# A transformer block with self and cross attention: one visit per pair for the value products, and all steps in a new order

## The edit

The list of steps is rewritten from the sixth line of steps on. The eight value products of a self pair and its denominators D stand in one block (pair 3 in 6 and 2, pair 5 in 4 and 4, with the second part behind the first scores of the next pair; D 7 between the fourth and fifth unit of pair 7, as before), where they stood in two blocks of four. All other steps are the same steps in another order, in the cross stage and in the feed-forward part too; banks, waits and the sums' assignment follow from the list by the same functions. The instructions and their number stay.

```diff
     do(("K", 0, 0), ("K_low", 0, 0), ("K_again", 0, 0), ("Q", 0), ("load", "qk", 4), ("turn", 1, 0), ("turn", 1, 1), ("V", 0, 0), ("h_low", 2))
     do(("V", 0, 1), ("h_low", 3), ("Q_low", 0), ("split", "qk", 1), ("fill", 1), ("X", 0, 0), ("K", 0, 1), ("X", 0, 1), ("X", 0, 4), ("V", 0, 2))
     do(("K_low", 0, 1), ("K_again", 0, 1), ("X", 0, 5), ("V", 0, 3), ("bias", 0), ("X", 0, 2), ("X", 0, 3), ("X", 0, 6), ("X", 0, 7), ("columns", 0))
...
-    do(("S", 2, 0), ("X", 3, 0), ("S", 2, 1), ("X", 3, 1), ("S", 2, 2), ("recip", 1), ("Y", 0), ("S", 2, 3), ("X", 3, 2), ("S", 2, 4), ("normalise", 1))
-    do(("o_high", 1), ("X", 3, 3), ("S", 2, 5), ("S", 2, 6), ("o_low", 1), ("X", 3, 4), ("S", 2, 7), ("V", 1, 6), ("X", 3, 5), ("K", 4, 0))
-    do(("X", 3, 6), ("X", 3, 7), ("columns", 3), ("move", 3), ("K_low", 4, 0), ("K_again", 4, 0), ("P", 2, 0), ("P", 2, 1), ("P", 2, 2), ("P", 2, 3))
-    do(("split", "qk", 5), ("split", "o", 3), ("Y", 1), ("load", "o", 6), ("Q", 4), ("Q_low", 4), ("K", 4, 1), ("K_low", 4, 1), ("K_again", 4, 1))
-    do(("load", "qk", 8), ("V", 1, 7), ("P", 2, 4), ("P", 2, 5), ("P", 2, 6), ("recip", 2), ("P", 2, 7), ("D", 2))
...
-    do(("S", 6, 0), ("X", 7, 0), ("S", 6, 1), ("X", 7, 1), ("D", 5), ("S", 6, 2), ("recip", 5), ("S", 6, 3), ("X", 7, 2), ("S", 6, 4), ("normalise", 5))
-    do(("o_high", 5), ("X", 7, 3), ("S", 6, 5), ("S", 6, 6), ("X", 7, 4), ("S", 6, 7), ("o_low", 5), ("X", 7, 5), ("X", 7, 6), ("X", 7, 7))
-    do(("columns", 7), ("move", 7), ("P", 6, 0), ("P", 6, 1), ("P", 6, 2), ("P", 6, 3), ("add", 6, 5), ("add", 6, 6), ("add", 6, 7), ("split", "qk", 9))
-    do(("split", "o", 7), ("Y", 5), ("load", "o", 10), ("split", "ff", 0), ("P", 6, 4), ("P", 6, 5), ("P", 6, 6), ("P", 6, 7))
...
-    do(("S", 7, 0), ("S", 7, 1), ("D", 6), ("S", 7, 2), ("recip", 6), ("S", 7, 3), ("S", 7, 4), ("normalise", 6), ("S", 7, 5), ("S", 7, 6))
-    do(("o_low", 6), ("S", 7, 7), ("table", "Sqrt"), ("o_high", 6), ("split", "ff", 1), ("P", 7, 0), ("P", 7, 1), ("P", 7, 2), ("P", 7, 3))
-    do(("D", 7), ("recip", 7), ("split", "qk", 10), ("split", "qk", 11), ("P", 7, 4), ("P", 7, 5), ("P", 7, 6), ("P", 7, 7), ("Y", 6), ("load", "o", 11))
...
-    do(("cross_X", 4, 0), ("cross_X", 4, 1), ("move", 12), ("Q", 13), ("Q_low", 13), ("o_high", 8), ("o_low", 8), ("split", "o", 10))
-    do(("cross_S", 2, 0), ("cross_S", 2, 1), ("split", "qk", 15), ("D", 9), ("recip", 9), ("cross_P", 1, 0), ("cross_P", 1, 1), ("normalise", 9))
-    do(("cross_X", 5, 0), ("cross_X", 5, 1), ("move", 13), ("Q_low", 14), ("Q", 14), ("Y", 8), ("load", "o", 13), ("o_high", 9), ("o_low", 9))
...
-    do(("o_high", 15), ("o_low", 15), ("Y", 14), ("Y", 15), ("split", "ff", 5), ("residual", 1), ("warm", 12, PV_BANK), ("root", 3), ("table", "Gelu"))
-    do(("centre", 3), ("bias", 2), ("turn_own", 1), ("h_low", 5), ("warm", 5, PV_BANK))
-    do(("ring", RING))
-    do(("gate", 0))
-    do(("gate", 1), ("linear", 0), ("hidden_high", 0), ("hidden_low", 0))
-    do(("gate", 2), ("linear", 1), ("hidden_high", 1), ("hidden_low", 1))
-    do(("gate", 3), ("linear", 2), ("hidden_high", 2), ("hidden_low", 2), ("down", 0))
-    do(("gate", 4), ("linear", 3), ("hidden_high", 3), ("hidden_low", 3), ("down", 1))
-    do(("gate", 5), ("linear", 4), ("hidden_high", 4), ("hidden_low", 4), ("down", 2))
-    do(("gate", 6), ("linear", 5), ("hidden_high", 5), ("hidden_low", 5), ("down", 3))
-    do(("gate", 7), ("linear", 6), ("hidden_high", 6), ("linear", 7), ("hidden_low", 6), ("hidden_high", 7), ("hidden_low", 7), ("down", 4))
-    do(("down", 5), ("down", 6), ("down", 7), ("residual", 2), ("store",))
+    do(("move", 0), ("K_low", 1, 0), ("table", "Exp"), ("load", "qk", 5), ("K_again", 1, 0), ("Q_low", 1), ("split", "wv", 1), ("split", "qk", 2))
+    do(("K", 1, 0), ("K_low", 1, 1), ("V", 0, 4), ("K_again", 1, 1), ("Q", 1), ("K", 1, 1))
+    do(("ring", RING), ("V", 0, 5))
...
+    do(("S", 0, 0), ("V", 0, 6), ("X", 1, 0), ("S", 0, 1), ("V", 0, 7), ("X", 1, 1), ("S", 0, 2), ("S", 0, 3), ("X", 1, 2), ("S", 0, 4), ("S", 0, 5))
+    do(("X", 1, 3), ("S", 0, 6), ("X", 1, 4), ("S", 0, 7), ("X", 1, 5), ("X", 1, 6), ("K", 2, 0), ("X", 1, 7), ("V", 1, 0), ("columns", 1))
+    do(("split", "o", 0), ("P", 0, 0), ("P", 0, 1), ("P", 0, 2), ("P", 0, 3), ("K_low", 2, 0), ("P", 0, 4), ("P", 0, 5), ("P", 0, 6), ("P", 0, 7))
+    do(("D", 0), ("Q_low", 2), ("move", 1), ("split", "ctx"), ("Q", 2), ("K_low", 2, 1))
+    do(("S", 1, 0), ("split", "qk", 3), ("split", "o", 1), ("K", 2, 1), ("V", 1, 1), ("V", 1, 2), ("K_again", 2, 0), ("X", 2, 0), ("S", 1, 1))
+    do(("X", 2, 1), ("S", 1, 2), ("recip", 0), ("S", 1, 3), ("S", 1, 4), ("normalise", 0), ("V", 1, 3), ("X", 2, 2), ("S", 1, 5), ("S", 1, 6))
+    do(("split", "qk", 4), ("X", 2, 3), ("X", 2, 4), ("X", 2, 5), ("X", 2, 6), ("X", 2, 7), ("K_low", 3, 0), ("S", 1, 7), ("o_high", 0), ("columns", 2))
+    do(("K_again", 2, 1), ("K_low", 3, 1), ("Q_low", 3), ("split", "o", 2), ("K", 3, 0), ("move", 2), ("load", "qk", 6), ("K_again", 3, 0))
+    do(("K", 3, 1), ("Q", 3), ("load", "o", 5), ("V", 1, 4), ("V", 1, 5), ("P", 1, 0), ("P", 1, 1), ("P", 1, 2), ("o_low", 0), ("K_again", 3, 1))
+    do(("P", 1, 3), ("P", 1, 4), ("P", 1, 5), ("P", 1, 6), ("P", 1, 7), ("D", 1), ("split", "qk", 5))
+    do(("S", 2, 0), ("S", 2, 1), ("S", 2, 2), ("X", 3, 0), ("X", 3, 1), ("Y", 0), ("recip", 1), ("S", 2, 3), ("X", 3, 2), ("S", 2, 4), ("load", "qk", 7))
+    do(("S", 2, 5), ("normalise", 1), ("o_high", 1), ("X", 3, 3), ("K_again", 4, 0), ("X", 3, 4), ("V", 1, 6), ("o_low", 1), ("X", 3, 5))
+    do(("X", 3, 6), ("S", 2, 6), ("K", 4, 0), ("X", 3, 7), ("load", "o", 6), ("S", 2, 7), ("Q", 4), ("V", 1, 7), ("K_low", 4, 0), ("Y", 1))
+    do(("K", 4, 1), ("columns", 3), ("move", 3), ("K_low", 4, 1), ("load", "qk", 8), ("P", 2, 0), ("P", 2, 1), ("P", 2, 2), ("P", 2, 3), ("P", 2, 4))
+    do(("P", 2, 5), ("P", 2, 6), ("P", 2, 7), ("D", 2), ("Q_low", 4))
+    do(("S", 3, 0), ("recip", 2), ("S", 3, 1), ("K_again", 4, 1), ("X", 4, 0), ("X", 4, 1), ("S", 3, 2), ("normalise", 2), ("S", 3, 3), ("S", 3, 4))
+    do(("X", 4, 2), ("S", 3, 5), ("S", 3, 6), ("o_low", 2), ("o_high", 2), ("X", 4, 3), ("X", 4, 4), ("S", 3, 7), ("Q", 5), ("K", 5, 0), ("X", 4, 5))
+    do(("X", 4, 6), ("Y", 2), ("X", 4, 7), ("P", 3, 0), ("P", 3, 1), ("split", "o", 3), ("columns", 4), ("K_again", 5, 0), ("K_low", 5, 0))
+    do(("move", 4), ("P", 3, 2), ("P", 3, 3), ("P", 3, 4), ("P", 3, 5), ("load", "o", 7), ("Q_low", 5), ("load", "qk", 9), ("split", "qk", 6))
+    do(("K", 5, 1), ("X", 5, 0), ("X", 5, 1))
+    do(("S", 4, 0), ("split", "o", 4), ("S", 4, 1), ("P", 3, 6), ("load", "ca_wv"), ("P", 3, 7), ("D", 3), ("K_again", 5, 1), ("K_low", 5, 1))
+    do(("S", 4, 2), ("recip", 3), ("S", 4, 3), ("S", 4, 4), ("S", 4, 5), ("o_high", 3), ("X", 5, 2), ("normalise", 3), ("X", 5, 3), ("K_again", 6, 0))
+    do(("o_low", 3), ("X", 5, 4), ("S", 4, 6), ("load", "ca_wk"), ("X", 5, 5), ("K", 6, 0), ("S", 4, 7), ("X", 5, 6), ("X", 5, 7), ("columns", 5))
+    do(("move", 5), ("K_low", 6, 0), ("K_again", 6, 1), ("load", "o", 8), ("split", "qk", 7), ("split", "o", 5), ("Y", 3), ("split", "ca_wv", 0))
+    do(("Q", 6), ("K", 6, 1), ("P", 4, 0), ("P", 4, 1), ("P", 4, 2), ("P", 4, 3), ("P", 4, 4), ("P", 4, 5), ("P", 4, 6), ("P", 4, 7), ("D", 4))
+    do(("Q_low", 6), ("K_low", 6, 1))
+    do(("S", 5, 0), ("X", 6, 0), ("X", 6, 1), ("recip", 4), ("S", 5, 1), ("S", 5, 2), ("S", 5, 3), ("X", 6, 2), ("normalise", 4), ("S", 5, 4))
+    do(("X", 6, 3), ("S", 5, 5), ("o_high", 4), ("S", 5, 6), ("S", 5, 7), ("X", 6, 4), ("o_low", 4), ("K", 7, 0), ("load", "qk", 10), ("X", 6, 5))
+    do(("X", 6, 6), ("K_again", 7, 0), ("X", 6, 7), ("columns", 6), ("K_low", 7, 0), ("move", 6), ("load", "o", 9), ("add", 5, 6), ("P", 5, 0))
+    do(("split", "qk", 8), ("P", 5, 1), ("P", 5, 2), ("P", 5, 3), ("split", "o", 6), ("add", 5, 7), ("Q", 7), ("Y", 4), ("split", "ca_wv", 1))
+    do(("K", 7, 1), ("X", 7, 0), ("load", "qk", 11), ("X", 7, 1), ("Q_low", 7), ("K_low", 7, 1))
+    do(("S", 6, 0), ("S", 6, 1), ("load", "w2"), ("K_again", 7, 1), ("P", 5, 4), ("P", 5, 5), ("P", 5, 6), ("P", 5, 7), ("D", 5), ("recip", 5))
+    do(("S", 6, 2), ("X", 7, 2), ("S", 6, 3), ("S", 6, 4), ("o_high", 5), ("S", 6, 5), ("normalise", 5), ("X", 7, 3), ("S", 6, 6), ("X", 7, 4))
+    do(("S", 6, 7), ("o_low", 5), ("X", 7, 5), ("X", 7, 6), ("X", 7, 7), ("columns", 7), ("move", 7), ("add", 6, 5), ("add", 6, 6), ("load", "o", 10))
+    do(("split", "qk", 9), ("split", "o", 7), ("Y", 5), ("add", 6, 7), ("recip", 6), ("P", 6, 0), ("P", 6, 1), ("P", 6, 2), ("split", "ff", 0))
+    do(("P", 6, 3), ("P", 6, 4), ("P", 6, 5), ("P", 6, 6), ("P", 6, 7), ("D", 6))
+    do(("S", 7, 0), ("S", 7, 1), ("S", 7, 2), ("normalise", 6), ("S", 7, 3), ("o_low", 6), ("S", 7, 4), ("S", 7, 5), ("S", 7, 6), ("recip", 7))
+    do(("S", 7, 7), ("o_high", 6), ("split", "ff", 1), ("normalise", 7), ("split", "qk", 10), ("split", "qk", 11), ("fill_cross",), ("load", "o", 11))
```

(67 more changed lines are left out.)

## The program it belongs to

```python
def _attention(xq, xkv, wq, wk, wv, wo, bo):
    q = (xq @ wq).reshape(B, S, N_HEADS, D_HEAD)
    k = (xkv @ wk).reshape(B, T, N_HEADS, D_HEAD)
    v = (xkv @ wv).reshape(B, T, N_HEADS, D_HEAD)
    attn = softmax(jnp.einsum('bihd,bjhd->bhij', q, k) * D_HEAD ** -0.5, axis=-1)
    out = jnp.einsum('bhij,bjhd->bihd', attn, v).reshape(B, S, D_ATTN)
    return out @ wo + bo
h = _layernorm(x, ln1_g, ln1_b)
x = _attention(h, h, sa_wq, sa_wk, sa_wv, sa_wo, sa_bo) + x
h = _layernorm(x, ln2_g, ln2_b)
x = _attention(h, cond_emb, ca_wq, ca_wk, ca_wv, ca_wo, ca_bo) + x
h = _layernorm(x, ln3_g, ln3_b)
p = h @ ff_w1 + ff_b1
a, gate = (p[..., :D_FF], p[..., D_FF:])
h = a * gelu(gate) @ ff_w2 + ff_b2
return h + x
```

## Where the time went without the edit

| | before |
|---|---|
| three runs | 238.76, 239.0, 257.28 us; median 239.0 us |
| profiled execution, its own time | 238.89 us |
| its span on the slowest core | 236.9 us (all cores 235.6 to 236.9) |
| TensorE busy | 223.9 us (95%) |
| VectorE busy | 176.3 us (74%) |
| ScalarE busy | 144.8 us (61%) |
| GpSimd busy | 136.6 us (58%) |
| chain that ended last | PE 78%, DVE 12%, ACT 5%, issue 2% |

### Its profile

How to read it: one execution, slowest core, us unless ns; L and a number is a source line. 1 busy time by engine, 2 the same in 40 slices (tenths; PEclk the granted TensorE clock), 3 DMA queues, 4 the chain that set the end, 5 groups by cost and what they waited for, 6 DMA issues and landing times.

```text
span 236.9 us, 4441 instructions; the slowest of 8 cores (235.6 to 236.9 us)
## 1 busy us (share of the span) xinstructions
PE 223.9 (95%) x1512; PEld 179.0 (76%) x1512; DVE 176.3 (74%) x314; ACT 144.8 (61%) x294; POOL 136.6 (58%) x116
## 2 busy tenths in 40 slices
PE   7599999999999999999999999997889999988994
PEld 7487789769769778777697777694677786677994
DVE  3979875668847759789999996259677998875543
ACT  3456677355566557466466546868978877556441
POOL 8142829945935935959996777693317558542000
PEclk9979999999999999999999999999999999999999
DMA  5994260050022242079320580068120022000001
GB/s 152 274 233 156 53 133 0 3 133 1 3 44 70 45 93 40 7 148 240 78 69 8 114 191 23 3 147 252 45 48 2 3 41 28 3 0 3 0 0 47
DMA packets 14405, 17.36 MB, mean 73 GB/s; under 512 B 6032, under 2 KB 9840, under 8 KB 13936
## 3 DMA queue, kind: packets, MB, share of 16 engines
q1 hardware_dynamic: 14240, 17.07, 30.3%
q10 hardware_dynamic: 144, 0.01, 0.0%
HBM read 12.58 MB, written 0.26 MB: 54 GB/s over the span
## 4 chain that ended last, share of the span: by engine, by line
PE 78%; DVE 12%; ACT 5%; issue 2%; DMA 1%; POOL 1%; DVEq 0%; ACTq 0%; POOLq 0%
PE psum L522 54%; PE psum L628 13%; PE psum L595 6%; PE psum L742 3%; DVE recip L937 2%; DVE h_full L861 2%; DMA probs<-in_x 1%; DVE keys L896 1%; PE psum L771 1%; ACT queries L1071 1%; PE psum L711 1%; DVE cross_keys L968 1%; DVE max_parts L912 1%; DVE o_lo L948 1%; ACT queries_late L1071 1%
## 5 line engine op out<-in xcount | busy, mean ns | idle before, releaser
L1099 ACT ACTIVATE probs<-psum 128x512 f32<-128x512 f32 (+1 forms) x80 | 44.0, 595 | 19.6 <-PE psum L522 17.6
L1232 POOL TENSOR_TENSOR prob_sums<-prob_sums,probs 128x512 f32<-128x512 f32 x39 | 50.4, 1293 | 5.6
L912 DVE TENSOR_REDUCE max_parts<-psum 128x1 f32<-128x512 f32 x64 | 41.5, 679 | 15.0 <-PE psum L595 14.7
L522 PEld LDWEIGHTS psum<-queries,keys 128*128 128x128 f32 x256 | 35.3, 189 | 5.3 <-issue 3.4
L522 PE MATMUL psum<-queries,keys 128*128 128x256 f32 x256 | 38.0, 285 | 0.1
L937 DVE RECIPROCAL recip<-psum 128x256 f32<-128x256 f32 x16 | 28.1, 1755 | 5.3 <-PE psum L522 5.0
L628 PE MATMUL psum<-probs,values 128*64 128x256 f32 x256 | 31.1, 385 | 0.0
L522 PE MATMUL psum<-h_both,pair_wqk_hi 128*128 128x512 f32 (+1 forms) x96 | 27.7, 377 | 2.6 <-POOL pair_wqk_lo L1203 2.5
L1203 POOL TENSOR_TENSOR pair_wqk_lo<-pair_wqk,pair_wqk_hi 128x512 fp32r<-128x512 f32 (+1 forms) x16 | 16.2, 1013 | 22.1 <-DVE pair_wqk_hi L874 11.1
L1071 ACT ACTIVATE queries<-psum 64x256 fp32r<-64x256 f32 x48 | 18.1, 378 | 14.3 <-PE psum L522 13.9
L1232 POOL TENSOR_TENSOR prob_sums<-probs 128x512 f32<-128x512 f32 (+1 forms) x12 | 15.5, 1289 | 19.3 <-ACT probs L1099 19.3
(11 more groups left out here) (116 smaller groups left out, 454.9 us busy)
## 6 DMA issues: line engine op xcount, KB each, us to landing
keys<-keys SPq DMA_DIRECT2D x32, 128.0 KB, 2.4
pair_wqk<-in_qk_self SPq DMA_DIRECT2D x8, 256.0 KB, 4.7
w<-in_ff_w SPq DMA_DIRECT2D x1, 2048.0 KB, 9.9
probs<-in_x SPq DMA_DIRECT2D x4, 256.0 KB, 4.6
wv<-in_sa_wv SPq DMA_DIRECT2D x2, 512.0 KB, 8.2
pair_wo<-in_sa_wo SPq DMA_DIRECT2D x8, 128.0 KB, 8.5
pair_wqk<-in_q_cross SPq DMA_DIRECT2D x8, 128.0 KB, 2.5
pair_wo<-in_ca_wo SPq DMA_DIRECT2D x8, 128.0 KB, 2.9
```

Source lines behind the costliest of these rows:

```text
L522: mm = pe.matmul(out_ap, w, x, start=first and i == 0, stop=last and i == len(pairs) - 1, skip_group_check=True)
L912: dve.tensor_reduce(m_part[:, h, t, half:half + 1], psum[:, bank_of(item), :], AX.X, ALU.max).then_inc(s_x_read, 1)
L1099: act.activation(prob(U)[0:n, :], psum[0:n, bank, :], ACT.Exp, scale=SCALE).then_inc(s_exp, 1)
L1232: pool.tensor_tensor(total, first, prob(U)[0:n], ALU.add).then_inc(s_acc, 1)
```

## Expected

TensorE was taken to bound the kernel where the change acts. From 239.0 us, 1.9 for fewer visits and 1.6 for the cross stage came off and 0.7 for new waits was added: 236.2 us, range 233.2 to 239.8 us.

## On the chip

The edit cost 1.5% of the run time.

The kernel became slower: 242.53 us (median of four runs, lowest 241.6) against 238.88 us, ratio 1.0146 with a 95% interval of 1.0113 to 1.0179, which is 3.5 us. One run of each kernel (255.8 and 257.28 us) is left out of the ratio, as in some runs, whatever the kernel, cores of one die get a lower clock. The profiled execution took 242.32 us; its slowest core spans 240.3 us, the seven others 236.2 to 237.7 us.

A forecast was written before the change was run, and what follows sets the result against it.

The forecast's parts named there:

- the term for new waits: Self turns: a 4.2 us visit frees no ring bank and asks more of ScalarE and VectorE; 0.7 us added.
- The strongest rival in the forecast: Self turns: bunched sums and evictions cost TensorE 0.5 us in each of seven, cross stage gives nothing; 240.6 us, no own chance.
- The cost of a visit to the value products: Self stage: TensorE switching to value products and back costs about 0.27 us; 17 visits become 10, saving 1.9 us.
- A third of the cross stage's idle time: Cross stage to feed-forward, 156 to 216 us: earlier queries and loads win a third of TensorE's 5.1 us idle, 1.6 us.

## Afterwards

### Why the prediction was wrong

**The main cause.** The kernel became 3.5 us slower because the new list of steps puts a 768 KB load of the cross attention's key weights directly ahead of a small transfer (twice 1 KB) on the same DMA queue, the row of maxima without which the scores of pair 5 cannot start. The small transfer landed 5.4 to 7.0 us after its issue where it had taken 1.9 to 2.2 us, every core's TensorE waited 1.8 to 4.1 us, and on four of eight cores the clock fell from 2.4 to 1.2 GHz with the wait, for 1.5 to 2.6 us more. The slowest core sets the time. With that load alone put back the new order took 238.07 us, 0.5% less than before (ratio 0.9922 to 0.9977); with it directly behind the row 237.88 us; and the old order with the load and the key copies before it moved ahead of the row took 241.96 us, 1.2% more.

**The step that failed: the term for new waits, 0.7 us.** The forecast said that only gaps and the cost of going from one kind of product to another can change, which holds, but it sized the new waits from PSUM banks, ScalarE and VectorE alone and put waits for a DMA at nothing, without a reason. The late row and the lower clock that came with it cost 4.7 us (the ratio of 1.0146 against 0.995 with the load put back). The order of the list is also the order of the transfer queue, and here a transfer's time depended on what stood ahead of it: the row took 1.9 to 2.2 us in the kernel before, 2.0 to 3.0 us with the large load right behind it, and 5.4 to 7.0 us right behind the load. The diff showed it: ahead of the row of pair 5 stood first the key copies, which wait for TensorE, and then the load. The Trainium skill, "DMA: Bandwidth & Descriptors", section "Queues, rings and completion order", says that each DMA engine takes the descriptors of one ring in their order and that the semaphore's write comes after every earlier write of that DMA engine. By that rule a small transfer cannot report before the load ahead of it on the same engines has been written, and the traces agree: 7.0 us for the row beside 7.6 us for the load, issued 0.7 us earlier, on the slowest core.

**The strongest rival in the forecast was another one.** It was that bunched sums and evictions make TensorE wait half a microsecond in every turn, 240.6 us. There is some truth in that. With the value products gathered in the old order and nothing else moved, TensorE waited 1.7 and 1.9 us for PSUM banks in two turns and the kernel took 1.2% longer. The new order avoids those two waits by placing other steps there. That it would be a DMA was not considered, and the range ended at 239.8 us.

**The cost of a visit to the value products: right in kind, too small.** It was put at 0.27 us from three gaps between rows of the trace. The turn of pair 2, with the same work, takes 17.95 us with two visits and 17.59 us with one, on the three cores looked at: 0.36 us, and 0.34 us where nothing but the value products was moved. Seven visits less are by this one turn about 2.5 us, not 1.9. The Trainium skill, "TensorEngine Tiling (Array Packing)", section "Key Properties", says that a change of the tiling mode drains TensorE. The value products are the 128*64 ones among 128*128 ones, so the trace agrees that a change costs; which part of the 0.36 us is the tile and which the change from fp32r to float32 operands was not separated.

**A third of the cross stage's idle time: not there.** 1.6 us were expected, because queries and loads are brought forward there. From the last self output projection (Y 7) to the first transpose it is 5.02 us before and 4.90 us in the new order with the load put back. From that transpose to the first feed-forward product the fastest core takes 52.92 us before and 52.91 us after, although one step for the values V of the cross attention, 1.4 us, was moved from ahead of the transposes into it. TensorE's idle time there was filled with that step and opened ahead of the transposes (0.77 and 0.31 us where it had been 0.56 us), where TensorE waits for VectorE's normalised rows. Net: nothing on the fastest core. On others the stage takes up to 53.9 us before and, with the load put back, up to 54.9 us, 2.0 us of it waits for two other rows of maxima.

**The waits for VectorE: 0.7 us was too little for them too.** In the new order without the late row TensorE waits 0.25, 0.78 and 0.35 us for VectorE in the turns of pairs 5 and 6, 1.4 us. The forecast had read that VectorE is busy 11.3 to 11.8 of 12 us there, and took too little for it. With 2.5 us won, 1.4 us lost and nothing from the cross stage the sum is 239.2 - 1.1 = 238.1 us (239.2 us is the median of the kernel before beside these runs), and the kernel with the load put back took 238.07 us. The traces bear the 1.1 us out up to the cross stage: the median core starts the transposes ahead of it at 161.2 us with the load put back and at 162.3 us before. That the whole comes out so exactly is in part luck, as the slowest core of either kernel is set by waits in the cross stage.

On the slowest core of the profile this adds up only roughly: 4.1 us of waiting and 2.6 us of lower clock, less the 0.95 us that TensorE would have waited for VectorE later, are 5.7 us, and at the transposes core 6 is 5.6 us behind the same core with the load put back; on core 7 the wait of 2.8 us at full clock leaves 1.8 us. The ends of the slowest cores lie only 4.2 us apart (240.3 and 236.1 us), because with the load put back the slowest core loses its 2.0 us in the cross stage. Core 6 waited longest as its load took 7.6 us where the others took 5.6 to 6.4 us; why the load was slower there is open.

### What to carry to other kernels

When a list of steps is reordered, follow the DMA queue as an engine of its own: for every small transfer that releases the bottleneck engine, read what stands ahead of it, and which of those transfers waits for something and so holds the rest back. Put large loads that are needed late behind the small urgent transfer; here that took the time from 242.5 to 237.9 us. The rows of the cross stage are late on some cores too; what delays them there was not looked into. And work that needs neither a bank nor another engine, like these value products, is the cover for the waits of its neighbours: gather it only if something else takes that place. Gathered alone it cost 1.2% here.

### What was not expected of the hardware

The clock's fall behind a short wait was not the same on cores that run the same program: waits of 2.10 and 2.51 us went with a fall to 1.2 GHz and waits of 2.39 and 2.77 us did not. With the value products gathered in the old order, where every core waited 1.90 to 1.93 us for a PSUM bank in the turn of pair 4, the clock was lower on five cores and full on three. What decides it is open. As the slowest of eight cores sets the time, a wait of about 2 us on each of them costs more than it does on the median core: the seven other cores end at 236.2 to 237.7 us, close to the 235.6 to 236.9 us of before, while the kernel is 3.5 us slower.
